# A message-passing layer on one core: the last group's scoring, the gate products on h, and 1/sqrt by square root and reciprocal

## The chip, the cores and the metric

The kernel runs on one core of a Trainium2 chip. The metric is the device time of one execution in microseconds (us), as the median of several runs. The engines have names of two kinds: PE is TensorE (PEld its weight loads), DVE is VectorE, ACT is ScalarE, POOL is GpSimd and SP is SyncE, which here only issues DMAs and counts semaphores. A trailing q (DVEq) is an engine's own instruction queue.

## The reference, cut to what matters

The inputs are 6250 nodes with 128 features, and 200000 edges sorted by their target node.

```python
h = relu(ln(x @ W1 + b1, g1, bt1))
h_src = h[row]                                   # row = source, col = target of an edge
ef = concatenate([h_src, h[col]], axis=1)
edge_weights = sigmoid(relu(ef @ We1 + be1) @ We2 + be2)[:, 0]
aggr = segment_sum(edge_weights[:, None] * h_src, col, num_segments=n)
gate = sigmoid(concatenate([h, aggr], axis=-1) @ Wg + bg)
h_new = gate * aggr + (1.0 - gate) * h
out = layernorm(x + ln(h_new, g2, bt2))          # the second one has no gain and no bias
```

## The kernel before, in words

The nodes lie in 49 blocks of 128. The first stage, up to about 75 us, computes h and two projections of it and stores them to tables in DRAM. Then 320 groups of 512 edges are worked off in a loop over rounds of 8. For each group GpSimd issues four indirect gathers of 128 rows each (line 897), which bring the source's projection and its h into a ring of 8 slots (`region`). A first part of the edges (72 further groups) takes another way, by counted slots and sums of chunks (`ps_chunk`, lines 586 to 613), in the same rounds.

Each group k goes through this chain: VectorE builds a onehot of the targets (515), TensorE spreads the targets' projection by it (531), VectorE adds the sources' part (`add_a`, 536) and scores the edges (541), which together are `score_group`; ScalarE takes the sigmoid (546) and weighs the transposed onehot with it (550, `weigh_group`); TensorE has transposed the onehot for it (519) and then sums the rows into `ps_sum`, one bank of PSUM (556, `sum_group`); VectorE adds this to `aggrT` (560, `add_group`, which first loads the group's first node into a register, 1556). `sum_group` waits for the `add_group` of the group before. The loop has a lag, so that behind it the last group has still to be scored and the last two to be summed.

Since the edges are sorted by target, blocks of nodes are finished during the loop. From the fourth round of units on, each round finishes a pair of blocks: gate products, a mix, statistics (`block_stats`), 1/sqrt of the variance by a bit trick and three Newton steps on VectorE (`newton_begun`, `newton_turns`, `newton_shift`, 14 small instructions that wait for one another by semaphores), and the normalisation on ScalarE (`norm`, 1067) as scale `rstd` and bias `shift`. A pair's second normalisation comes one round later, through the buffer `out_stage`, from which SyncE stores it (787); ScalarE writes the buffer again only when that store has landed (`pair_out`).

Behind the loop stand, in each engine's program: the second normalisation of the last pair (`last_pair`, and `pair_out(PAIRS + 1, ...)` on ScalarE); the last scores and sums; the two sums of chunks (1838); and a test (`any_more`) of a rare case that isn't taken here. Then `all_done` lets TensorE multiply the sums of the seven blocks that are left (four at the start, three at the end, `REST_BLOCKS`) with the gate's second weight half. These go through gate sigmoid (1130), product (1888), transposes (1391), mix (1892), statistics (1898, 1903), Newton, normalisation (ScalarE blocks 0 to 3 at 1067, VectorE the last three at 1916), gain and residual (1928, 1930), and once more statistics, Newton and normalisation. SyncE stores them by three DMAs (842, 845, 846).

The ScalarE side of the second normalisation of a pair in before:

```python
def pair_out(n, stored_n):
    act.wait_ge(pair_shift_set, n)
    act.wait_ge(pair_stored, stored_n)
    for t in range(2):
        last = norm(pair_norm, pair_y[:, t, :], out_stage[:, t, :], 2 + t)
    last.then_inc(pair_staged, 1)
```

The first stage normalises all 49 blocks with a square root on ScalarE (937), a reciprocal (1416) and a product (1418) on VectorE.

## Time and profile before

| | us |
|---|---|
| median of 3 runs | 1742.55 |
| lowest and highest run | 1740.26, 1744.26 |
| the profiled execution, own time | 1743.8 |
| its span in the trace | 1742.0 |
| POOL busy | 1252.4 (72%) |
| DVE busy | 1365.0 (78%) |
| PE busy | 1279.9 (73%) |
| ACT busy | 763.8 (44%) |
| mean granted clock of TensorE | 0.914 |

The shares are means over the whole span. The loop of the gathers lasts from 76.7 to 1700.3 us, and the change lies behind it, so the stretch from 1699 us to the end has to be read by itself. Times in the rows are counted from the span's start.

### The profile page before, as it was taken

The numbers are of one execution on the slowest core, as the hardware profiler recorded it, in microseconds if no ns is written. First come the engines' busy times: TensorE is split into PE (matmuls) and PEld (weight loads), VectorE is DVE, ScalarE is ACT, GpSimd is POOL, SyncE is SP. The second block draws the span as 40 slices with busy tenths as digits, with TensorE's granted clock in tenths as the row PEclk, the third lists the DMA queues.
The fourth block names the chain that finished last, engine by engine and source line by source line (L and its number), as shares of the span: only waits on it lengthen the run. The fifth ranks groups of instructions, "written<-read, shape, count | busy, mean of one in ns | idle before, by whom it ended". The sixth has DMA issues, their size and how long they took to land.

```text
span 1742.0 us, 49059 instructions
## 1 busy us (share of the span) xinstructions
PE 1279.9 (73%) x12092; PEld 1091.7 (63%) x12093; DVE 1365.0 (78%) x6529; ACT 763.8 (44%) x2505; POOL 1252.4 (72%) x1304
## 2 busy tenths in 40 slices
PE   6757777777777767497787777877768787777773
PEld 6735555555555555487777666767767676767662
DVE  7888988898888887486677777777777777877775
ACT  4632222222222223364454555545555554555552
POOL 3277777777777777777777777777777777777770
PEclk9979888988898888899998999999999999999996
DMA  6765555555555555666666666656666666666661
GB/s 168 207 207 153 150 152 153 153 150 151 153 153 151 148 152 153 184 193 180 177 184 193 188 181 182 183 178 184 189 191 181 182 184 179 184 194 187 183 179 38
DMA packets 224040, 297.40 MB, mean 171 GB/s; under 512 B 47110, under 2 KB 169946, under 8 KB 223806
## 3 DMA queue, kind: packets, MB, share of 16 engines
q0 software_dynamic: 61440, 167.85, 33.6%
q1 hardware_dynamic: 161568, 128.76, 25.9%
q10 hardware_dynamic: 992, 0.33, 0.1%
q8 instruction: 16, 0.26, 0.1%
q14 instruction: 24, 0.20, 0.0%
HBM read 280.48 MB, written 15.64 MB: 170 GB/s over the span
## 4 chain that ended last, share of the span: by engine, by line
POOL 46%; issue 20%; DVE 17%; PE 7%; DMA 6%; DVEq 2%; POOLq 1%; SPq 1%; ACT 1%; ACTq 0%
POOL region L897 46%; DMA region<-node_table,idx_stage 2%; PE psum L556 2%; DVE relu_dot L541 2%; DVE psum L536 2%; DVE parts L573 2%; PE psum L531 1%; DMA idx_stage<-src_idx 1%; DVE parts L572 1%; DVEq L1556 1%; DVE onehotT L515 1%; DMA parts<-slot_rows 1%; DVE rank L1593 1%; DVE xT L1572 1%; DVE xT L1591 1%
## 5 line engine op out<-in xcount | busy, mean ns | idle before, releaser
L897 POOL DMA_INDIRECT region<-node_table,idx_stage x1280 | 1233.0, 963 | 419.2 <-issue 414.2
L546 ACT ACTIVATE weight<-score,be_bc 128x4 f32<-128x4 f32 x321 | 95.5, 297 | 828.4 <-DVE relu_dot L541 817.0
L556 PE MATMUL psum<-weighted,region 128*128 128x128 f32 x2576 | 398.1, 303 | 5.7 <-ACT weighted L550 5.7
L531 PE MATMUL psum<-b_window,onehotT 128*128 128x128 bf16 x3840 | 293.2, 231 | 121.3 <-DVE onehotT L515 121.1
L550 ACT ACTIVATE weighted<-psum,weight 128x128 f32<-128x128 bf16 x1284 | 367.0, 368 | 24.3 <-PE psum L519 7.7
L556 PEld LDWEIGHTS psum<-weighted,region 128*128 128x128 f32 x2576 | 352.5, 212 | 6.0 <-ACT weighted L550 6.0
L531 PEld LDWEIGHTS psum<-b_window,onehotT 128*128 128x128 bf16 x3840 | 243.4, 104 | 143.6 <-DVE onehotT L515 138.9
L541 DVE SCALAR_TENSOR_TENSOR relu_dot<-psum,we_bc 128x128 bf16<-128x128 f32 x1284 | 296.6, 287 | 11.0
L536 DVE TENSOR_TENSOR psum<-psum,region 128x512 f32<-128x512 f32 x321 | 221.6, 690 | 55.3 <-SPq L739 53.0
L613 PE MATMUL psum<-parts 128*128 128x128 f32 x784 | 139.9, 303 | 143.7 <-DVE parts L607 143.0
L560 DVE TENSOR_TENSOR aggrT<-aggrT,psum 128x128 f32 x322 | 91.5, 284 | 169.5 <-issue 108.8
L613 PEld LDWEIGHTS psum<-parts 128*128 128x128 f32 x784 | 108.2, 200 | 168.8 <-issue 158.5
L586 PE MATMUL psum<-parts 128*128 128x256 bf16 x1176 | 203.7, 284 | 2.3 <-DVE parts L1636 1.2
L519 PE MATMUL psum<-ident_bf,onehotT 128*128 128x128 bf16 x1284 | 132.7, 229 | 51.4 <-ACT weighted L550 50.3
L578 PE MATMUL psum<-parts 128*128 128x500 bf16 (+1 forms) x300 | 100.2, 375 | 75.6 <-DVE parts L573 61.4
L519 PEld LDWEIGHTS psum<-ident_bf,onehotT 128*128 128x128 bf16 x1284 | 92.0, 103 | 73.0 <-ACT weighted L550 52.2
L588 PE MATMUL psum<-chunk_window,parts 128*128 128x128 bf16 x1176 | 136.4, 227 | 0.0
L515 DVE TENSOR_SCALAR onehotT<-node_bc,lane 128x512 bf16<-128x512 bf16 x320 | 119.7, 374 | 9.0 <-issue 7.7
L601 ACT ACTIVATE parts<-psum,unit_weight 128x128 f32<-128x128 f32 x392 | 122.8, 364 | 6.4
L573 DVE TENSOR_SCALAR parts<-iota_sb,place_f,xT 128x250 f32<-128x250 f32 (+1 forms) x300 | 122.1, 408 | 0.0
L586 PEld LDWEIGHTS psum<-parts 128*128 128x128 bf16 x1176 | 110.0, 102 | 17.1 <-issue 4.2
L578 PEld LDWEIGHTS psum<-parts 128*128 128x128 bf16 x300 | 30.3, 101 | 137.9 <-DVE parts L573 132.9
(186 smaller groups left out, 1463.7 us busy)
## 6 DMA issues: line engine op xcount, KB each, us to landing
node_bc<-node_rows SPq DMA_DIRECT2D x323, 128.0 KB
b_window<-b_table SPq DMA_DIRECT2D x323, 96.0 KB
parts<-slot_rows SPq DMA_DIRECT2D x50, 512.0 KB
region<-node_table,idx_stage POOLq DMA_INDIRECT x1280
parts<-node_table SPq DMA_DIRECT2D x50, 128.0 KB
b_table<-parts SPq DMA_DIRECT2D x7, 672.0 KB, 6.4
node_table<-h_all SPq DMA_DIRECT2D x7, 448.0 KB, 4.0
node_table<-aggrT SPq DMA_DIRECT2D x7, 448.0 KB, 3.0
```

The source lines that it names most:

```text
L515: return eng.tensor_scalar(onehotT[:, i, :, :].rearrange("p t n -> p (t n)"), node_bc[:, window, :], lane0[:, 0:1], None, ALU.is_equal)
L519: last = eng.transpose(ps_onehot[:, t, :], onehotT[:, i, t, :], ident_bf[:, :])
L531: last = eng.matmul(ps_z[i][:, t, :], onehotT[:, i, t, :], b_window[:, window, k, :], start=(k == 0), stop=(k == 2))
L536: return eng.tensor_tensor(ps_z[i], ps_z[i], ring_a(slot), ALU.add)
L541: last = eng.scalar_tensor_tensor(relu_dot[:, t, :], ps_z[i][:, t, :], 0.0, we2_bc[:, :], ALU.max, ALU.mult, accum_out=score[:, i, t:t + 1])
L550: last = eng.activation(weighted[:, i, t, :], of[:, t, :], ACT.Copy, scale=weight[:, i, t:t + 1])
L556: last = eng.matmul(ps_sum, ring[:, slot * TILES + t, D:2 * D], weighted[:, i, t, :], start=(t == 0), stop=(t == TILES - 1))
L573: return eng.tensor_scalar(at_tile_word[:, i, 0:SLOT_TILES[c]], iota_sb[:, 0:SLOT_TILES[c]], place_f[:, batch, 1, t:t + 1], lo_dl_word[:, ...
L586: eng.matmul(ps_unit[m % 2][:, t, :], onehot_row[:, u2, 0, c], block_parts[:, u2, k, :], start=(k == 0), stop=False)
L588: last = eng.matmul(ps_unit[m % 2][:, t, 0:D], onehot_row[:, u2, 1, c], chunk_window[:, chunk_of(tile), k, :], start=False, stop=(k == 2))
L613: last = eng.matmul(ps_chunk[:, chunk_of(2 * m + t), :], h_edge[:, m % 2, t, :], weighted_unit[:, m % 2, t, :], start=False, stop=True, sk ...
L897: pool.indirect_dma_start(out=ring[:, k * TILES + t, :], out_offset=None, in_=table[:, :], in_offset=bass.IndirectOffsetOnAxis(ap=idx_stag ...
```

## The change

The change has these parts. All but one act behind the last gather.

1. `last_pair` is gone from VectorE, `pair_out` of the last pair from ScalarE, and the store of `out_stage` behind the loop from SyncE. The last pair's second normalisation goes with that of the rest: its statistics are taken behind `all_done`, its mean and variance become columns 8 and 9 of `rest_norm`, ScalarE normalises it in place in `pair_y`, and SyncE stores it from there.
2. The two register loads of `chunk_node` stand ahead of the loops.
3. TensorE's products of the gate on h stand ahead of the last transposes and sums; before, they stood behind them.
4. 1/sqrt of the rest is a square root on ScalarE and a reciprocal on VectorE, with one load of the activation table behind the gate's sigmoids.
5. In the second round ScalarE normalises three blocks and VectorE four, neither waiting for the other, and SyncE stores in the order: last pair, the last three blocks by two DMAs, the first four.

```diff
-            sp.wait_ge(pair_staged, PAIRS + 1)
-            sp.dma_start(out_blocks[:, PAIR_BLOCK + 2 * PAIRS - 2:PAIR_BLOCK + 2 * PAIRS, :], out_stage).then_inc(pair_stored, 16)
...
             sp.wait_ge(out_set, 1)
-            sp.dma_start(rest_blocks(out_blocks, 0), rest_blocks(h_all, 0)).then_inc(stored, 16)
+            sp.dma_start(out_blocks[:, PAIR_BLOCK + 2 * PAIRS - 2:PAIR_BLOCK + 2 * PAIRS, :], pair_y).then_inc(stored, 16)
             b, n = REST_BLOCKS[1]
-            sp.wait_ge(out_set, 2)
+            sp.wait_ge(rest_step, REST_STEPS)
             sp.dma_start(out_blocks[:, b:BLOCKS - 1, :], h_all[:, b:BLOCKS - 1, :]).then_inc(stored, 16)
             sp.dma_start(out[(BLOCKS - 1) * P:N, :], h_all[0:LAST, BLOCKS - 1, :]).then_inc(stored, 16)
-            sp.wait_ge(stored, 16 * 3)
+            sp.wait_ge(out_set, 2)
+            sp.dma_start(rest_blocks(out_blocks, 0), rest_blocks(h_all, 0)).then_inc(stored, 16)
+            sp.wait_ge(stored, 16 * 4)
...
             h_out(HALVES * BLOCKS - 1, count)
-            pair_out(PAIRS + 1, 16 * (PAIRS + 1))
             weigh_group(lambda k: EDGE_GROUPS + k + LEAD, -1)
...
+            act.preload_act_table(ACT.Sqrt)
+
+            def rest_deviations(turn, n):
+                act.wait_ge(rest_mv_set, turn)
+                act.activation(rest_norm["sd"][:, 0:n], rest_norm["mv"][:, 0:n, 1], ACT.Sqrt, bias=eps[:, 0:1]).then_inc(rest_sd_set, 1)
+                act.wait_ge(rest_shift_set, turn)
+
             b, n = REST_BLOCKS[0]
-            act.wait_ge(rest_shift_set, 1)
+            rest_deviations(1, REST_N + 2)
             for t in range(n):
                 last = norm(rest_norm, h_all[:, b + t, :], h_all[:, b + t, :], t)
             last.then_inc(rest_normed, 1)
-            act.wait_ge(rest_shift_set, 2)
-            for t in range(n):
+            for t in range(2):
+                last = norm(rest_norm, pair_y[:, t, :], pair_y[:, t, :], REST_N + t)
+            last.then_inc(out_set, 1)
+            rest_deviations(2, REST_N)
+            for t in range(n - 1):
                 last = norm(rest_norm, h_all[:, b + t, :], h_all[:, b + t, :], t)
             last.then_inc(out_set, 1)
...
             sum_half(HALVES * BLOCKS - 1, count)
+            for i in range(2):
+                rest_gate(i, 0, hT_all)
             pe.wait_ge(weighted_set, EDGE_GROUPS - 2 + LEAD)
             transpose_onehotT(pe, (EDGE_GROUPS - 1) % 2).then_inc(onehot_psum, 1)
...
-            for i in range(2):
-                rest_gate(i, 0, hT_all)
             pe.wait_ge(all_done, 1)
...
+            chunk_node = [dve.value_load(chunk_first_int[0:1, c:c + 1], min_val=0, max_val=BIG) for c in range(CHUNKS)]
             dve.wait_ge(xb_set, STEPS)
             dve.memset(pair_y, 0.0).then_inc(pair_mixed, 1)
...
             onehot_half(HALVES * BLOCKS - 1, count, BLOCKS - 1)
-            last_pair(lambda c: PAIRS * PAIR_STEPS + c)
-            chunk_node = [dve.value_load(chunk_first_int[0:1, c:c + 1], min_val=0, max_val=BIG) for c in range(CHUNKS)]
             tail = lambda k: EDGE_GROUPS + k + LEAD
             score_group(tail, -1)
...
+            for t in range(2):
+                dve.bn_stats(stats[:, 0, t, :], pair_y[:, t, :])
...
-                last.then_inc(rest_step, 1)
-                dve.wait_ge(rest_step, step(2))
-                after = lambda c: step(2 + c)
-                newton_begun(rest_norm, rest_step, after)
-                newton_turns(rest_norm, rest_step, after, 0, NEWTON)
-                newton_shift(rest_norm, rest_step, after, rest_shift_set)
...
+                last.then_inc(rest_mv_set, 1)
+                dve.wait_ge(rest_sd_set, turn)
+                dve.reciprocal(rest_norm["rstd"][:, 0:n_all], rest_norm["sd"][:, 0:n_all]).then_inc(rest_step, 1)
+                dve.wait_ge(rest_step, step + 1)
+                dve.scalar_tensor_tensor(rest_norm["shift"][:, 0:n_all], rest_norm["mv"][:, 0:n_all, 0], -1.0, rest_norm["rstd"][:, 0:n_all], ALU.mult, ALU.mult).then_inc(rest_shift_set, 1)
...
-            rest_rstd(lambda c: 7 + LAST_STEPS + c)
-            dve.wait_ge(out_set, 1)
-            norm_last().then_inc(out_set, 1)
+            rest_rstd(2, 10)
+            norm_rest(own + [(before - 1, before - 1)])
```

How the change moves instructions is best seen in the engines' programs. Line numbers of the changed kernel are up to 13 higher. On TensorE, between the last products of the chunk part (613) and the end, before:

```order
L613 MATMUL psum<-parts 128x128 [waits h_edge_set,unit_onehot_set]
L613 MATMUL psum<-parts 128x128
L519 MATMUL psum<-ident_bf,onehotT 128x128 [waits weighted_set]
L519 MATMUL psum<-ident_bf,onehotT 128x128 x3
L556 MATMUL psum<-weighted,region 128x128 [waits aggr_set,weighted_set]
L556 MATMUL psum<-weighted,region 128x128 x3
...
L1381 MATMUL psum<-hT_all,wg_sb 128x512
L1381 MATMUL psum<-hT_all,wg_sb 128x384
L1381 MATMUL psum<-aggrT,wg_sb 128x512 [waits all_done]
L1381 MATMUL psum<-aggrT,wg_sb 128x384
```

The same place in the changed kernel:

```order
L616 MATMUL psum<-parts 128x128 [waits h_edge_set,unit_onehot_set]
L616 MATMUL psum<-parts 128x128
L1358 MATMUL psum<-hT_all,wg_sb 128x512
L1358 MATMUL psum<-hT_all,wg_sb 128x384
L522 MATMUL psum<-ident_bf,onehotT 128x128 [waits weighted_set]
L522 MATMUL psum<-ident_bf,onehotT 128x128 x3
L559 MATMUL psum<-weighted,region 128x128 [waits aggr_set,weighted_set]
L559 MATMUL psum<-weighted,region 128x128 x3
...
L1358 MATMUL psum<-aggrT,wg_sb 128x512 [waits all_done]
L1358 MATMUL psum<-aggrT,wg_sb 128x384
```

The two rows on `hT_all` have moved from behind the sums to ahead of the transposes. (The pair of rows of 556 or 559 stands twice, once for each of the last two groups.)

On VectorE, behind the loop, before (`xT` is the tensor in which the pair's small buffers lie):

```order
L607 TENSOR_TENSOR parts<-iota_sb,slots_dl 128x256 [waits unit_summed]
L1725 BN_STATS stats<-xT 128x6 x2
L1730 BN_AGGR xT<-stats 128x2 [waits pair_step]
...
L1752 SCALAR_TENSOR_TENSOR xT<-xT 128x4 [waits pair_step]
L1831 TENSOR_LOAD chunk_first_int
L1831 ISA x2
L1831 TENSOR_LOAD chunk_first_int
L1831 ISA x2
L536 TENSOR_TENSOR psum<-psum,region 128x512 [waits z_psum,groups_ready]
L541 SCALAR_TENSOR_TENSOR relu_dot,score<-psum,we_bc 128x128 [waits z_added]
```

The same place in the changed kernel:

```order
L610 TENSOR_TENSOR parts<-iota_sb,slots_dl 128x256 [waits unit_summed]
L539 TENSOR_TENSOR psum<-psum,region 128x512 [waits z_psum,groups_ready]
L544 SCALAR_TENSOR_TENSOR relu_dot,score<-psum,we_bc 128x128 [waits z_added]
L544 SCALAR_TENSOR_TENSOR relu_dot,score<-psum,we_bc 128x128 x3
L1565 TENSOR_LOAD first_row
```

Nothing stands any more between the last onehot of the chunk part and the last group's scores.

On ScalarE, from the gate's sigmoids to the end, in the changed kernel:

```order
L1129 ACTIVATE region<-psum,bg_col 128x512 [waits gate_psum]
L1129 ACTIVATE region<-psum,bg_col 128x384 [waits gate_psum]
L1130 ACT_TABLE_LOAD
L1134 ACTIVATE xT<-xT,eps 128x9 [waits rest_mv_set]
L1068 ACTIVATE h_all<-h_all,xT 128x128 [waits rest_shift_set]
L1068 ACTIVATE h_all<-h_all,xT 128x128 x3
L1068 ACTIVATE xT<-xT 128x128 x2
L1134 ACTIVATE xT<-xT,eps 128x7 [waits rest_mv_set]
L1068 ACTIVATE h_all<-h_all,xT 128x128 [waits rest_shift_set]
L1068 ACTIVATE h_all<-h_all,xT 128x128 x2
```

In before, the two sigmoids were followed by twice four normalisations of `h_all`, and there was no table load and no square root.

## Rows read from the trace of the kernel before

**Rows 1.** The page's costliest group; columns: busy us, mean ns, idle before.

```profile
L897 POOL DMA_INDIRECT region<-node_table,idx_stage x1280 | 1233.0, 963 | 419.2 <-issue 414.2
```

**Rows 2.** The chain that ended last, 1699 to 1721; start us, us, what.

```profile
...
1699.35 5.45 DMA region<-node_table,idx_stage
...
1707.56 3.12 DMA out_dram<-xT
...
1715.13 4.23 PE psum L1381 x6
```

**Rows 3.** Timeline 1709 to 1720; start us, us, instruction, [idle before].

```profile
1709.18 0.70 DVE L536 TENSOR_TENSOR psum<-psum,region 128x512 f32<-128x512 f32 x1 [1.34 <-issue]
1710.76 0.88 ACT L1067 ACTIVATE xT<-xT 128x128 f32<-128x128 f32 x2 [7.69 <-DMA out_dram<-xT]
1711.20 0.85 DVE L1838 SCALAR_TENSOR_TENSOR aggrT<-psum,chunk_ok,aggrT 128x128 f32 x2 [0.15 <-DVE aggrT L560]
1713.06 2.08 PE L556 MATMUL psum<-weighted,region 128*128 128x128 f32 x8 [5.72 <-ACT weighted L550]
1714.92 3.19 PE L1381 MATMUL psum<-hT_all,wg_sb 128*128 128x512 f32 x4
1715.26 0.29 DVE L560 TENSOR_TENSOR aggrT<-aggrT,psum 128x128 f32 x1 [3.22 <-PE psum L556]
1717.91 2.08 PE L1381 MATMUL psum<-aggrT,wg_sb 128*128 128x512 f32 x4
1719.38 1.23 ACT L1130 ACTIVATE region<-psum,bg_col 128x512 f32<-128x512 f32 x2 [6.38 <-PE psum L1381]
```

**Rows 4.** Windows of 2 us; column six is the granted clock.

```profile
...
1704.00:1706.00 2.00, 1.56 (x11) 1.55 (x12) 1.71 (x11) 0.00 (x0) 0.00 (x0) 0.77 0.02 4
...
1718.00:1720.00 2.00, 1.99 (x5) 0.63 (x3) 0.00 (x0) 0.62 (x1) 0.00 (x0) 0.82 0.00 0
```

**Rows 5.** Timeline of TensorE, 1700 to 1708.

```profile
1700.78 1.11 PE L556 MATMUL psum<-weighted,region 128*128 128x128 f32 x8
1704.44 0.71 PE L613 MATMUL psum<-parts 128*128 128x128 f32 x4 [2.11 <-DVE parts L607]
1704.99 0.54 PE L519 MATMUL psum<-ident_bf,onehotT 128*128 128x128 bf16 x4
1705.32 2.02 PE L556 MATMUL psum<-weighted,region 128*128 128x128 f32 x8
```

**Rows 6.** The semaphore instruction of line 1883 (VectorE's queue).

```profile
L1883 DVEq EVENT_SEMAPHORE  x1: 21/21/21, 1716.9 to 1716.9; - x1
```

**Rows 7.** Timeline: table load, the first normalisation, the rest's first Newton turn.

```profile
4.32 1.28 ACT L927 ACT_TABLE_LOAD   x1 [4.19 <-issue]
...
15.91 0.30 ACT L937 ACTIVATE sd<-mv,eps 128x7 f32<-128x7 f32 x1 [5.02 <-DVE mv L1411]
16.24 0.20 DVE L1416 RECIPROCAL rstd<-sd 128x7 f32<-128x7 f32 x1 [0.36 <-ACT sd L937]
16.48 0.17 DVE L1418 SCALAR_TENSOR_TENSOR shift<-mv,rstd 128x7 f32<-128x7 f32 x1
...
1724.22 0.58 DVE L1903 BATCH_NORM_AGGREGATE xT<-stats 128x2 f32<-128x6 f32 x7
...
1727.34 0.17 DVE L1752 SCALAR_TENSOR_TENSOR xT<-xT 128x7 f32<-128x7 f32 x1
```

**Rows 8.** Timeline of the end, 1735 to 1739.

```profile
1735.62 1.65 ACT L1067 ACTIVATE h_all<-h_all,xT 128x128 f32<-128x128 f32 x4 [6.44 <-DVE xT L1752]
...
1737.31 0.86 DVE L1916 TENSOR_SCALAR h_all<-h_all,xT 128x128 f32<-128x128 f32 x3 [1.72 <-ACT h_all L1067]
1737.36 0.41 SPq L842 DMA_DIRECT2D out_dram<-h_all  x1
...
1738.62 0.39 SPq L846 DMA_DIRECT2D out_dram<-h_all  x1
```

**Rows 9.** Window of 0.5 us at the end; last columns DMA share, GB/s.

```profile
...
1740.50:1741.00 0.50, 0.00 (x0) 0.00 (x0) 0.00 (x0) 0.00 (x0) 0.00 (x0) 0.50 0.14 43
```

More of the change, by code:

```diff
@@ L193, in norm_words @@
             names, held = ("var", "w", "t", "rstd", "shift"), {}
+            held["sd"] = carve(xT_flat, spare + 8 * n, [n], f32)
             for i, name in enumerate(names):
@@ L1374, in _ @@
                     transpose_pair(p + (PAIRS + 1))
-            def rest_gate(i, half, of):
-                n = REST_BLOCKS[i][1]
-                return pe.matmul(ps_rest_gate[i][:, 0:n * P], wg_sb[:, half, :], rest_columns(of, i), start=(half == 0), stop=(half == 1))
-            for i in range(2):
-                rest_gate(i, 0, hT_all)
             pe.wait_ge(all_done, 1)
@@ L1919, in _ @@
+            before = REST_BLOCKS[0][1]
+            own = [(before + t, REST_BLOCKS[1][0] + t) for t in range(REST_BLOCKS[1][1])]
             dve.wait_ge(rest_step, 2)
-            rest_rstd(lambda c: 2 + c)
-            norm_last().then_inc(rest_step, 1)
-            dve.wait_ge(rest_step, 3 + LAST_STEPS)
+            rest_rstd(1, 3)
+            norm_rest(own)
+            dve.wait_ge(rest_step, 5)
             for i in (1, 0):
```

60 lines of the change are left out of this document (27 added, 33 removed).

## The prediction

> **What bounds the kernel now.** I read the page's costly groups first, then the chain that ended last, and then the timeline of its last 43 us. GpSimd issues 1280 indirect gathers, 963 ns each, and its idle time is 419.2 us, of which 414.2 is its own issue time [rows 1]. So for 1280 x 1.29 us, nearly all of the span, nothing is worth anything that doesn't shorten a gather's issue. The change doesn't touch them. What it can gain lies behind the last gather, which was issued at 1699.35 and had landed at 1704.80 [rows 2]; the span ends at 1742.0.
>
> There the reader is to see four stretches. (1) VectorE starts to score the last group only at 1709.18, 4.4 us after its data landed, because an inverse square root of the last pair of blocks and two register loads (the 1.34 us of idle before it) stand ahead [rows 3]. (2) ScalarE couldn't have weighed it earlier than 1710.76 anyway: it waited 7.69 us for a store of an output buffer (issued at 1707.56, landed 3.12 us later), since it had to write that buffer first [rows 2, 3]. (3) TensorE sums the group from 1713.06 for 2.08 us, and runs the gate products on h and then on the sums, so that the first sigmoid of the gate starts at 1719.38 [rows 3]. (4) Two rounds of statistics and normalisation, then three stores, the last issued at 1738.62 [rows 7, 8].
>
> **The front: from the landing to the gate.** All of it hangs in one chain, so I run it again with the durations of the rows. The group's scoring can start at 1704.9 and takes what it took before: 1709.18 to 1710.85, 1.67 us, so it ends at 1706.6. The sigmoid of the scores ends at 1706.9. That is earlier than TensorE can use it. TensorE has just finished the products of line 613 (start 1704.44, the next group starts at 1704.99 [rows 5]). Now come the products on h, in the low clock: 1714.92 to 1717.91 before, so 2.99 us [rows 3], to about 1707.95. Then the transposes of the onehot (0.5 us) and the sum of the last group but one; in before these took from 1704.99 to 1707.34, 2.35 us [rows 5], so the sum ends at 1710.3. ScalarE's weighing starts when the transposes are done, 1708.5. Sigmoid and weighing together fill the 1.42 us between 1711.64, the end of the buffer's writing, and 1713.06 in before [rows 3], so the weighing is done before 1709.9: hidden.
>
> The last sum needs the one accumulator bank, so it waits for VectorE's add of the sum before it: 0.29 us plus about 0.1 of semaphores, 1710.7. It takes 2.08 us in the low clock [rows 3] and 1.11 in the full one [rows 5]. VectorE meanwhile adds the two chunk sums (0.15 idle and 0.85 busy [rows 3]), loads a register (half of the 1.34 us for two, 0.7), and is free at 1712.35. Last add, 0.29: 1712.65. From the end of that add to the semaphore that releases TensorE it took 1.35 us (1715.55 to 1716.9 [rows 3, 6]), which nothing covers now: 1714.0. Two passes of the gate on the sums, 0.43 us each in the full clock and 0.85 in the low one, with load and tail 1.25 or 2.0 us.
>
> Which clock? In before the clock was full until about 1705.1 (0.77 as the mean of 1704 to 1706, after 2.11 us without a matmul) and came back near 1718.7 (0.82 in 1718 to 1720), 5.7 us after TensorE had begun to work at 1713.06 [rows 3 to 5]. In the changed kernel TensorE works on without a long gap from 1704.44; 5.7 us later is 1710.1. I take that: the sum at 1710.7 and the gate are in the full clock, and the sigmoid starts at 1715.25 in place of 1719.38. **Gain 4.1 us.** If the clock stays low through the gate: the last sum ends at 1712.8, the add at 1713.15, the release is at 1714.5 and the sigmoid at 1716.5: 2.8 us. If it is full from the first sum on: 4.9 us. The two ends bound the term.
>
> **The two inverse square roots.** From the end of the aggregation (1724.80) to the end of the last small instruction (1727.51) it is 2.71 us, in 14 dependent operations on 7 columns [rows 7]. The replacement stands in the same trace, in the first stage of the kernel: square root on ScalarE at 15.91, reciprocal at 16.24, the product for the shift from 16.48 to 16.65, so 0.77 us with the hand-over [rows 7]. The gain is 1.92 us each time. In the first round two more aggregations (0.58 / 7 = 0.08 each) stand ahead: 1.75. **Together 3.67 us.** Nine columns in place of seven are no term: seven columns cost 0.17 us where all is fixed cost. The reciprocal's own cost could differ (0.15 either way). The two extra statistics of the last pair, 0.4 us, run while VectorE waits for the gate (4 us before, over 1 us still), and ScalarE's two extra normalisations (0.39 each) run beside the VectorE work of the second round, which lasts about 3.5 us. The store of that pair goes out in the middle; before, it was out of sight too.
>
> The square root needs another activation table. The load takes 1.28 us in this trace [rows 7]. ScalarE is free of gate sigmoids at 1720.61, its square root is wanted at about 1724.97, and both shift together, so 4.3 us cover it: cost nothing. It would cost its length only if it stood behind the wait for the statistics. The Trainium skill (ScalarE: Activation LUTs, section What ACT_TABLE_LOAD costs) speaks against such a switch: it puts a switch to another set at about 2.66 us with the drain. By that figure the cover is still 1.6 us too long to lose anything, so the sum stays the same.
>
> **The end.** Now ScalarE does four blocks, and VectorE waits for it (1.72 us idle) and does three [rows 8]. After, they work side by side: ScalarE three, VectorE four, ready some 1.1 to 1.3 us after the shift, where the last was ready 2.6 us after. But the stores bound this: the first store went out 1.74 us after the shift (1735.62 to 1737.36), and from 1740.5 to 1741 only 0.14 of the DMA engines moved data, 43 GB/s, so two engines out of 16 were still at the last, odd-sized store of 106 rows [rows 8, 9]. These two engines carry the same bytes in the new order, and I count their work from the first store: it goes out 1.05 us after the shift. **Gain 0.7 us**, between 0.3 (the 256 KB store, now last, ends later) and 1.3 (the ready time counts alone).
>
> **At nothing.** The two register loads (1.34 us) move ahead of a loop at about 741 us. They delay VectorE once; GpSimd is the bound there and hardly waits for a free slot, so I take 0, at most 1.3. The removed store of SyncE and its wait are off the path once the buffer isn't reused.
>
> **The sum.** 4.1 + 3.67 + 0.7 = 8.5 us off the profiled execution: 1742.0 to 1733.5 in span, 1743.8 to 1735.3 in its own time. The median of the runs is 1742.55, so 1734.1. The runs spread from 1740.26 to 1744.26, which I add as 1.5 us to either end.
>
> **The rivals.**
> - *The low clock outlasts the gate.* The products on h stand ahead of the sums, so TensorE's order costs what the early scoring gives. Front 2.8 us, and the transposes behind the gate up to 0.4 slower: 1735.8. For it: the clock's return is only known from one place. Against: TensorE has no gap of 2 us before the last sum.
> - *The clock is back by the first sum.* Front 4.9: 1733.3.
> - *The last store takes all of its gain.* The 256 KB store is issued last, about 2.0 us after the shift, before it was first; if its landing takes as long as the last one's before, the end gains 0.3 or less: 1734.5 to 1735.
> - *The change doesn't do what it says:* another condition holds the scoring up to 1708 or 1709, for example TensorE being asked for the same bank. The trace shows only the two loads ahead of it. Front 1 us: 1737.2; within 0.2% only if the table load is uncovered too.
> - *Slower.* The gathers' issue takes longer in the new build. At 1280 gathers, 9.3 ns each on 1290 eat the 8.5 us and 3.5 more, the point from which the kernel is slower; at 12 ns it is 1749. Against: GpSimd's instructions are the same, and the runs shown differ by 4.0 us, 3.1 ns each.
>
> **How the numbers follow.** My forecast has 0.60 with a range of its own of 1732.2 to 1736.2; the low clock 0.17, the early clock 0.12, the store within these; the scoring held up 0.07; slower or no change by the gathers 0.04. The range takes in both clocks, the bounds of the end (0.4 and 0.6), the loads and the spread: 1731.3 to 1737.3. About 0.2% (3.5 us) is what a measurement of this kernel tells from no change; all cases but the last, and part of the one before it, are faster by more: 0.93 faster, 0.05 same, 0.02 slower.
>
> **What would show it.** In the changed profile: the last scoring starts within 0.3 us of the landing; the products on h follow line 613's products at once, in the low clock; the first gate sigmoid starts about 10.4 us after the landing (14.6 before); from the aggregation to the shift 0.8 us, twice; the table load between sigmoid and square root, with idle time behind it; four VectorE blocks beside three of ScalarE; the last store lands 5 to 5.5 us after the shift (about 6 before). I am wrong if TensorE's sums start later than 1708.5, or if the store of 256 KB ends the span.

## The result, and the profile after

| | before | changed |
|---|---|---|
| median, us | 1743.12 (6 runs) | 1734.2 (6 runs) |
| lowest and highest run | 1740.26, 1745.82 | 1732.72, 1737.88 |
| the profiled execution, own time | 1743.8 | 1735.01 |
| its span | 1742.0 | 1733.2 |
| mean granted clock of TensorE | 0.914 | 0.91 |

The ratio is 0.9948, with an interval of 0.9938 to 0.9958: about 9 us less, between 7.3 and 10.8.

The page of the changed kernel first, its costliest group (busy us, mean ns, idle before):

```profile
L898 POOL DMA_INDIRECT region<-node_table,idx_stage x1280 | 1232.9, 963 | 422.3 <-issue 415.6
```

The gathers cost what they did [rows 1]: 963 ns each. So the difference has to lie behind the last of them. Here is the timeline of the changed kernel from there to the first gate sigmoid (columns as in rows 3):

```profile
1700.81 0.95 POOL L898 DMA_INDIRECT region<-node_table,idx_stage  x1 [0.30 <-issue]
...
1705.06 0.75 PE L616 MATMUL psum<-parts 128*128 128x128 f32 x4 [2.22 <-DVE parts L610]
1705.61 3.19 PE L1358 MATMUL psum<-hT_all,wg_sb 128*128 128x512 f32 x4
1706.19 0.70 DVE L539 TENSOR_TENSOR psum<-psum,region 128x512 f32<-128x512 f32 x1 [1.18 <-SPq L742]
1706.31 0.50 SPq L746 DMA_DIRECT2D idx_stage<-src_idx  x1
...
1709.02 1.11 PE L559 MATMUL psum<-weighted,region 128*128 128x128 f32 x8
...
1710.27 0.29 DVE L563 TENSOR_TENSOR aggrT<-aggrT,psum 128x128 f32 x1 [2.42 <-PE psum L559]
1710.71 1.13 PE L559 MATMUL psum<-weighted,region 128*128 128x128 f32 x8 [0.58 <-DVE aggrT L563]
1710.71 0.84 DVE L1838 SCALAR_TENSOR_TENSOR aggrT<-psum,chunk_ok,aggrT 128x128 f32 x2
1712.39 0.29 DVE L563 TENSOR_TENSOR aggrT<-aggrT,psum 128x128 f32 x1 [0.84 <-PE psum L559]
1714.13 1.77 PE L1358 MATMUL psum<-aggrT,wg_sb 128*128 128x512 f32 x4 [2.29 <-DVEq L1882]
...
1715.30 1.23 ACT L1129 ACTIVATE region<-psum,bg_col 128x512 f32<-128x512 f32 x2 [4.88 <-PE psum L1358]
```

SyncE's DMA of `idx_stage` waits for the gathers. In before it starts 0.18 us after the landing (1704.98 against 1704.80), and I take the landing from it with that distance in every kernel here, in this one 1706.13. VectorE scores 0.06 us later. Whole executions differ in when the last gather is issued: 1695.55 to 1700.81 in the fourteen profiles of this study, and 1.46 us later here than in before. So I compare by stretches, each from one event to the next:

| stretch, us | before | changed |
|---|---|---|
| last gather issued to landing | 5.45 | 5.32 |
| landing to first gate sigmoid | 14.58 | 9.17 |
| gate sigmoid to end of the first aggregation | 5.42 | 5.54 |
| aggregation to first normalisation on ScalarE | 2.74 | 0.83 |
| first normalisation to end of the second aggregation | 5.34 | 5.34 |
| aggregation to second normalisation | 2.74 | 0.81 |
| second normalisation to the end of the span | 6.38 | 5.38 |
| sum | 42.65 | 32.39 |

The stretches give 10.3 us, the medians 9. With the 1.46 us of the last gather taken off, the spans differ by the 8.8 us that they show.

TensorE's clock, from windows of 2 us of the changed kernel (the first number behind the five engines is the granted clock):

```profile
1704.00:1706.00 2.00, 0.94 (x5) 0.89 (x6) 0.62 (x2) 0.00 (x0) 0.00 (x0) 0.90 0.71 145
1706.00:1708.00 2.00, 2.00 (x4) 0.71 (x3) 1.63 (x9) 0.11 (x1) 0.00 (x0) 0.50 0.05 4
1708.00:1710.00 2.00, 2.00 (x14) 1.45 (x12) 0.00 (x0) 0.91 (x4) 0.00 (x0) 0.75 0.29 81
```

1.00 is 2.4 GHz and 0.50 is 1.2 GHz, so 0.75 means that the full clock was back at 1709.0, half way through the window; 0.90 puts the fall at 1705.6. The h products ran in the low level, both sums in the full one.

The changed kernel's timeline of the first inverse square root:

```profile
1716.54 1.28 ACT L1130 ACT_TABLE_LOAD   x1
...
1720.13 0.71 DVE L1906 BATCH_NORM_AGGREGATE xT<-stats 128x2 f32<-128x6 f32 x9
1720.88 0.30 ACT L1134 ACTIVATE xT<-xT,eps 128x9 f32<-128x9 f32 x1 [3.06 <-DVE xT L1906]
1721.21 0.21 DVE L1909 RECIPROCAL xT<-xT 128x9 f32<-128x9 f32 x1 [0.37 <-ACT xT L1134]
1721.46 0.17 DVE L1911 SCALAR_TENSOR_TENSOR xT<-xT 128x9 f32<-128x9 f32 x1
```

The operations are those of the first stage with nine columns for seven, at the same durations but for 0.01 us [rows 7]. The table load ends 3.06 us before the square root starts. The end, timeline and then two windows of 0.5 us (last columns DMA share, GB/s):

```profile
1727.70 1.11 DVE L1916 TENSOR_SCALAR h_all<-h_all,xT 128x128 f32<-128x128 f32 x4
1727.82 1.27 ACT L1068 ACTIVATE h_all<-h_all,xT 128x128 f32<-128x128 f32 x3 [0.47 <-DVE xT L1911]
1728.83 0.40 SPq L844 DMA_DIRECT2D out_dram<-h_all  x1
...
1729.68 0.41 SPq L847 DMA_DIRECT2D out_dram<-h_all  x1
```

```profile
1731.00:1731.50 0.50, 0.00 (x0) 0.00 (x0) 0.00 (x0) 0.00 (x0) 0.00 (x0) 0.50 0.96 284
...
1732.00:1732.50 0.50, 0.00 (x0) 0.00 (x0) 0.00 (x0) 0.00 (x0) 0.00 (x0) 0.50 0.12 36
```

VectorE and ScalarE normalise side by side, and the first store goes out 1.01 us after ScalarE's first normalisation (1.74 before [rows 8]). At the end two engines are again alone with the odd-sized store: 0.12 here, 0.14 before [rows 9].

### The profile page after: what moved, and what is told of

Its sections match the earlier page's. It is cut to its first block, busy times and chain, and to the rows that moved or that the text cites. A ratio compares the mean times of both kernels' runs of the same rounds, so it can differ in the third digit from the quotient of the medians.

```text
span 1733.2 us, 49022 instructions
## 1 busy us (share of the span) xinstructions
PE 1285.1 (74%) x12092; PEld 1099.9 (63%) x12093; DVE 1359.2 (78%) x6492; ACT 766.9 (44%) x2507; POOL 1252.4 (72%) x1304
## 4 chain that ended last, share of the span: by engine, by line
POOL 45%; issue 20%; DVE 18%; PE 6%; DMA 6%; DVEq 2%; SPq 1%; POOLq 1%; ACT 1%; ACTq 0%
POOL region L898 45%; DMA region<-node_table,idx_stage 3%; DVE relu_dot L544 3%; DVE psum L539 2%; PE psum L559 2%; DVE parts L576 2%; PE psum L534 1%; DMA idx_stage<-src_idx 1%; DVEq L1565 1%; DVE parts L575 1%; DVE onehotT L518 1%; DVE rank L1602 1%; DVE xT L1600 1%; DVE xT L1581 1%; DVE aggrT L563 1%
## 5 line engine op out<-in xcount | busy, mean ns | idle before, releaser
L898 POOL DMA_INDIRECT region<-node_table,idx_stage x1280 | 1232.9, 963 | 422.3 <-issue 415.6
L534 PE MATMUL psum<-b_window,onehotT 128*128 128x128 bf16 x3840 | 298.8, 233 | 122.2 <-DVE onehotT L518 122.0
L534 PEld LDWEIGHTS psum<-b_window,onehotT 128*128 128x128 bf16 x3840 | 248.8, 105 | 144.9 <-DVE onehotT L518 140.3
```

Of the source, the lines that this page charges most:

```text
L534: last = eng.matmul(ps_z[i][:, t, :], onehotT[:, i, t, :], b_window[:, window, k, :], start=(k == 0), stop=(k == 2))
L898: pool.indirect_dma_start(out=ring[:, k * TILES + t, :], out_offset=None, in_=table[:, :], in_offset=bass.IndirectOffsetOnAxis(ap=idx_stag ...
```

## The experiments

Medians stand beside those of the kernel before on the same chip; kernels from different chips are compared by their ratio to it.

### Where the front's 5.4 us come from

The kernel before shows two waits that end at about the same time: VectorE's late scoring, and ScalarE's wait for the store of its output buffer [rows 2, 3]. The first two kernels take away one each, the third both. In **e1_scores_first** VectorE scores first:

```diff
-            last_pair(lambda c: PAIRS * PAIR_STEPS + c)
-            chunk_node = [...]
             tail = lambda k: EDGE_GROUPS + k + LEAD
             score_group(tail, -1)
+            last_pair(lambda c: PAIRS * PAIR_STEPS + c)
+            chunk_node = [...]
```

> The kernel before, with one edit: VectorE scores the last group ahead of the last pair's inverse square root and the two register loads; ScalarE still writes the store's buffer ahead of the weighing. Measured is the tail, from the start of the last gather's issue to the end of the span (before 42.65 us in its profile, after 32.39). Theory A (two waits stand in parallel, and the buffer's landing releases ScalarE at 1710.76 by itself): the scoring starts about 4 us earlier after the landing, the weighing doesn't; tail 42.0 to 42.9, median within 1 us of before. Theory B (VectorE's order alone was the bound): tail about 38.5, 4 us faster.

Measured: 1743.45 us (11 runs) against 1743.55, ratio 1.0002 [0.9993, 1.0010]. The scoring starts 0.06 us after the landing, the gate sigmoid 14.35 us after it (14.58 before). So theory A held. The timeline of e1 shows why:

```profile
1708.10 0.88 ACT L1067 ACTIVATE xT<-xT 128x128 f32<-128x128 f32 x2 [6.92 <-DMA out_dram<-xT]
...
1709.20 1.14 ACT L550 ACTIVATE weighted<-psum,weight 128x128 f32<-128x128 bf16 x4
```

The scores are ready early, and ScalarE still sits 6.92 us in front of the buffer. In **e2_weigh_first** ScalarE weighs first:

```diff
-            pair_out(PAIRS + 1, 16 * (PAIRS + 1))
             weigh_group(lambda k: EDGE_GROUPS + k + LEAD, -1)
+            pair_out(PAIRS + 1, 16 * (PAIRS + 1))
```

> The kernel before, with one edit: ScalarE weighs the last group ahead of the writing of the store's buffer; VectorE's order is the old one. Theory A: scores end at 1710.85 as before, so the weighing starts 0.65 us earlier, tail 42.0. Theory C (the 7.69 us wait for the buffer is the bound, and by itself worth what the change gains at the front): tail 38 to 39.

Measured: 1742.75 us (12 runs), 0.9999 [0.9991, 1.0008]; the sigmoid 12.89 us after the landing. ScalarE no longer waits for the store, but VectorE scores 4.05 us after the landing. The one profile looks 1.7 us better: its last sum starts 7.27 us after the landing in place of 8.26, of which 0.65 is what theory A gave to the order and 0.33 that the scoring was sooner, and the other 0.7 lies between that start and the sigmoid, where the products on h and on the sums took 4.36 us in place of 5.07 because the clock was back sooner. Twelve runs do not show any of it, so theory A holds and theory C is out. **e9_both_first** makes both edits:

> The kernel before with both waits of the last group taken away together: VectorE scores it ahead of the last pair's inverse square root, and ScalarE weighs it ahead of writing the output buffer. Alone, either left the time where it was. Theory A (two waits in parallel, and the front is worth something only when both are gone): the scoring starts within 0.3 us of the last landing, the weighing ends some 2 us later, the last sum starts 3 to 4 us earlier against the landing than in the kernel before, and the first gate sigmoid comes 11 to 12.5 us after the landing in place of 14.58; span and median 2.0 to 3.5 us under the kernel before, ratio 0.998 to 0.9988. Theory B (something else in the kernel before holds the front too, for instance the last pair's 14 small instructions, which now stand ahead of the last two adds, so that the wait only moves on to VectorE): the sigmoid comes 13.5 us or more after the landing and the ratio is 0.9992 to 1.0005.

Measured: 1739.76 us (11 runs) against 1741.29, 0.9992 [0.9983, 1.0001], the sigmoid 13.18 us after the landing: between the two theories in size, and by mechanism the second. Its timeline:

```profile
1706.55 1.14 ACT L550 ACTIVATE weighted<-psum,weight 128x128 f32<-128x128 bf16 x4
...
1709.48 0.16 DVE L1752 SCALAR_TENSOR_TENSOR xT<-xT 128x4 f32<-128x4 f32 x1
1710.39 0.88 ACT L1067 ACTIVATE xT<-xT 128x128 f32<-128x128 f32 x2 [2.70 <-DMA out_dram<-xT]
1711.56 0.29 DVE L560 TENSOR_TENSOR aggrT<-aggrT,psum 128x128 f32 x1 [1.92 <-issue]
1711.99 2.04 PE L556 MATMUL psum<-weighted,region 128*128 128x128 f32 x8 [5.71 <-DVE aggrT L560]
```

The group is weighed at 1707.7, and then TensorE stands 5.71 us. It needs the accumulator bank, whose content VectorE adds only at 1711.56, behind the last pair's inverse square root (to 1709.64) and three register loads (1.92 us). By then the clock is low again: the sum takes 2.04 us. Each reordering only moves the wait. What pays is what the change did: `last_pair` and two loads leave VectorE's queue, and the buffer with its wait leaves ScalarE's. No run takes only these out of the kernel before. The nearest is e3, next: the changed kernel without its new place for the products on h.

### The place of the h products

**e3_h_behind** is the changed kernel with the products on h behind the sums, as in before:

```diff
             sum_half(HALVES * BLOCKS - 1, count)
-            for i in range(2):
-                rest_gate(i, 0, hT_all)
...
+            for i in range(2):
+                rest_gate(i, 0, hT_all)
             pe.wait_ge(all_done, 1)
```

> The changed kernel with the gate's products on h put back behind the last sums. Theory A (the products ahead fill TensorE so that its clock is back for the last sum and the gate; without them the clock stays low, as in before): the first sum of the two ends about 1.3 us earlier, the last sum and the gate run in the low clock, the first gate sigmoid comes 1.0 us later after the landing than in the changed kernel (9.2 us there), tail 33.0 to 33.8. Theory B (the products stand in the way of transposes and sums, 3 us of TensorE's time at the wrong place): the sigmoid comes 1 to 2 us earlier, tail 30.5 to 31.5.

Measured: 1733.96 us (6 runs), 0.9949 [0.9936, 0.9962]; landing to sigmoid 8.88 us. Neither theory's size came, and the place is worth nothing that shows. Timeline and windows of e3:

```profile
1708.52 1.16 PE L559 MATMUL psum<-weighted,region 128*128 128x128 f32 x8 [2.36 <-ACT weighted L553]
1709.81 0.29 DVE L563 TENSOR_TENSOR aggrT<-aggrT,psum 128x128 f32 x1 [1.66 <-PE psum L559]
1709.97 2.71 PE L1358 MATMUL psum<-hT_all,wg_sb 128*128 128x512 f32 x3 [0.29 <-issue]
```

```profile
1707.80:1709.80 2.00, 1.16 (x8) 0.97 (x8) 0.35 (x1) 0.67 (x3) 0.00 (x0) 0.94 0.48 141
1709.80:1711.80 2.00, 1.83 (x2) 0.84 (x3) 0.49 (x2) 0.00 (x0) 0.00 (x0) 0.50 0.16 47
1711.80:1713.80 2.00, 2.00 (x5) 1.05 (x4) 0.28 (x2) 0.00 (x0) 0.00 (x0) 0.70 0.03 8
```

The last sum starts 3.28 us after the landing (4.58 in the changed kernel) and is in the full clock. But TensorE stood 2.36 us before it, and the h products behind it meet the low clock from 1709.6 to 1713.0. Ahead of the sums they delay the sum; behind them they delay the gate. In these two profiles, what one order gives, the other gives back. **e4_h_between** puts the products between the two sums, where TensorE waits for VectorE and ScalarE anyway:

```diff
-            for k in (-2, -1):
-                sum_group(lambda k: EDGE_GROUPS + k + LEAD, k)
+            sum_group(lambda k: EDGE_GROUPS + k + LEAD, -2)
+            for i in range(2):
+                rest_gate(i, 0, hT_all)
+            sum_group(lambda k: EDGE_GROUPS + k + LEAD, -1)
```

> The changed kernel with the gate's products on h between the last but one and the last sum. VectorE's add, the two chunk adds and the register load then run beside these products. Theory A: the clock comes back as in the changed kernel, since TensorE has no long gap, and the first gate sigmoid comes about 1.0 us earlier (8.2 us after the landing); tail 31.4, median 1 us under the changed kernel. Theory B of the last run says the same or slightly better than products behind (tail 31). If neither holds, because the last sum waits for the products in the low clock, tail 32.4 to 33.

Measured: 1736.07 us (5 runs, 1731.29 to 1736.76), 0.9956 [0.9943, 0.9970]; landing to sigmoid 8.46 us where theory A had 8.2, with the clock full throughout in the profile. The scoring starts only 1.00 us after the landing here, because VectorE still has the chunk part's onehot (line 610, 1703.73) to make when the rows land at 1703.06. The medians do not tell it from the changed kernel, and the 1 us that was expected does not show.

### The inverse square root and the table

**e5_newton** is the changed kernel with the bit trick and Newton on nine columns in place of square root, reciprocal and table load:

```diff
-            act.preload_act_table(ACT.Sqrt)
...
-                dve.wait_ge(rest_sd_set, turn)
-                dve.reciprocal(...)
...
+                newton_begun(rest_norm, rest_newton, after)
+                newton_turns(rest_norm, rest_newton, after, 0, NEWTON)
+                newton_shift(rest_norm, rest_newton, after, rest_shift_set)
```

> The changed kernel with the 14 small Newton instructions on VectorE in place of square root, reciprocal and table load (nine columns in the first round, again nine in the second). Theory A: from the end of the aggregation to the end of the shift 2.7 us in place of 0.8, twice; tail 36.2 (changed kernel 32.4), median 3.8 us above the changed kernel, so about 1738. Theory B (part of the Newton time would be hidden beside ScalarE or the stores, the chain isn't the bound everywhere): median at most 2 us above, near 1736.

Measured: 1734.53 us (5 runs) against 1741.02, 0.9962 [0.9948, 0.9975]. From aggregation to normalisation 2.76 us, twice, where the changed kernel has 0.83 and 0.81, so 3.88 us in the profile. The ratio is 0.0014 higher than the changed kernel's, 2.4 us, on another chip and with intervals of over 2 us on either: it agrees in sign, and doesn't contradict the size. Closer is the comparison on its own chip: e6 and e7 below ran there too, at 1732.48 and 1732.32 us, 2.1 and 2.2 us under e5. By their profiles they lose 0.8 and 1.3 us of their own against the changed kernel, so e5 would stand some 2.9 to 3.5 us above it. That is an estimate, and nearer to theory A's 3.8 than to theory B's 2.

**e7_table_late** moves the table load behind the wait for the first statistics:

```diff
-            act.preload_act_table(ACT.Sqrt)
...
                 act.wait_ge(rest_mv_set, turn)
+                if turn == 1:
+                    act.preload_act_table(ACT.Sqrt)
```

> The changed kernel with the load of the activation table moved behind ScalarE's wait for the first round's statistics, so that nothing covers it. Theory A (the instruction's 1.28 us is all it costs): from the end of the first aggregation to the shift 2.1 us in place of 0.8, tail 33.7, median 1.3 us above the changed kernel. Theory B (a switch of the set costs 2.66 us, as the Trainium skill, page ScalarE: Activation LUTs, section What ACT_TABLE_LOAD costs, says): 3.45 us and tail 35.0.

Its timeline:

```profile
1715.23 0.71 DVE L1906 BATCH_NORM_AGGREGATE xT<-stats 128x2 f32<-128x6 f32 x9
1715.96 1.28 ACT L1133 ACT_TABLE_LOAD   x1 [4.32 <-DVE xT L1906]
1717.26 0.30 ACT L1134 ACTIVATE xT<-xT,eps 128x9 f32<-128x9 f32 x1
1717.60 0.21 DVE L1909 RECIPROCAL xT<-xT 128x9 f32<-128x9 f32 x1 [1.65 <-ACT xT L1134]
```

From the aggregation's end (1715.94) to the normalisation (1718.05) it is 2.11 us in place of 0.83: uncovered, the load costs 1.28 us, its own length, as theory A had it. The median, 1732.32 us (0.9954 [0.9940, 0.9967]), can't show so little. The Trainium skill (ScalarE: Activation LUTs, section What ACT_TABLE_LOAD costs) gives about 1283 ns for the load, which these rows confirm, and a drain of about 1380 ns more, which they do not show. ScalarE had been idle for 4.32 us here, so there may have been nothing to drain. In the changed kernel the load starts at 1716.54, 0.01 us behind the end of the last sigmoid, and lasts 1.28 us too; what follows it there is covered. No run puts the load uncovered behind work of ScalarE.

### The end

**e6_old_end** gives the changed kernel the end of before: ScalarE four blocks, VectorE three behind a wait for them, the 256 KB store first.

```diff
+            sp.wait_ge(out_set, 2)
+            sp.dma_start(rest_blocks(out_blocks, 0), rest_blocks(h_all, 0)).then_inc(stored, 16)
             sp.wait_ge(rest_step, REST_STEPS)
...
-            for t in range(n - 1):
+            for t in range(n):
...
-            norm_rest(own + [(before - 1, before - 1)])
+            dve.wait_ge(out_set, 2)
+            norm_rest(own)
```

> The changed kernel with the second round's end of before: ScalarE normalises four blocks, VectorE waits for it and does three, and SyncE stores the first four blocks first and the 106 rows last. Theory A (side by side and stores sooner, worth what the two profiles differ by from the last shift to the end of the span, 6.41 against 5.42 us): 6.4 us from the last shift to the end, tail 33.4, median 1 us above the changed kernel. Theory B (two DMA engines with the 106 rows bound the end whatever stands ahead of them, so only the start of the first store counts): 6.1 us, tail 33.1.

Measured: 1732.48 us (5 runs), 0.9949 [0.9935, 0.9962]; from the second normalisation to the end 6.15 us in place of 5.38. So in the profile this part is worth 0.8 us, nearer to theory B's 6.1 than to A's 6.4. The median doesn't show it: its ratio is that of the changed kernel, 0.9948, within 0.0001. Timeline of e6:

```profile
1725.15 1.65 ACT L1068 ACTIVATE h_all<-h_all,xT 128x128 f32<-128x128 f32 x4 [0.47 <-DVE xT L1911]
1726.83 0.40 SPq L844 DMA_DIRECT2D out_dram<-h_all  x1
1726.84 0.86 DVE L1916 TENSOR_SCALAR h_all<-h_all,xT 128x128 f32<-128x128 f32 x3 [1.72 <-ACT h_all L1068]
```

The first store goes out 1.68 us after the normalisation's start, 0.67 later than in the changed kernel, which is nearly all of the 0.77.

The tails of e5, e6 and e7 as wholes are 37.24, 33.86 and 32.46 us, where 36.2, 33.1 to 33.4 and 33.7 were expected. Most of the difference lies ahead of the first aggregation, where the instructions are the changed kernel's in all three: from the last gather's issue to its landing it took 5.44, 6.18 and 5.04 us, and the front, from the landing to the first gate sigmoid, took 9.89, 8.36 and 7.60 us, against 9.17 in the changed kernel's first profile and 8.80 in its second (e11). So one and the same front scatters by 2.3 us, and by 1.7 us (13.76 to 15.43) if it is followed to the end of the first aggregation. In the first profile and e5 the low clock lay on the products on h; in e7 and e11 it lay on the gate products and the transposes behind them. A front of another kernel that is 1 us shorter in one profile shows nothing by that alone.

### A better version: the register loads

In the chain of the changed kernel that ended last, this stands between the end of the last add (1712.69) and the semaphore that frees TensorE (start us, us, what):

```profile
1712.83 0.31 DVEq L1846
1713.14 0.04 issue
1713.17 0.19 DVEq L1846
...
1713.52 0.54 issue
1714.06 0.03 DVEq L1882
```

Line 1846 loads the register of `any_more`, and the test of it is a branch: 1.37 us from add to release, 1.44 to TensorE's next product. **e8_loads_early** has e4's order, and this load and those of the last two groups' first nodes stand ahead of the last scoring:

```diff
             tail = lambda k: EDGE_GROUPS + k + LEAD
+            last_first = [dve.value_load(...) for k in (-2, -1)]
+            any_more = dve.value_load(most_more[0:1, 0:1], min_val=0, max_val=BLOCKS)
...
             score_group(tail, -1)
-            add_group(tail, -2, GROUPS - 2)
+            add_last(-2)
```

> The version with the products on h between the two last sums, and VectorE's three register loads (first nodes of the last two groups and the flag of the rare case) moved to the wait ahead of the last scoring. Theory A: the 0.6 us of the flag's load between the last add and the release of TensorE go (1.6 to about 1.0 us), the load ahead of the last add was hidden there; tail 31.0 to 31.4 in place of 31.7, median 1 to 1.5 us under the changed kernel. Theory B (the loads hold up the scoring by more than its slack of about 1 us): tail 32 or more.

Measured: 1728.8 us (5 runs, 1728.5 to 1730.45), 0.9933 [0.9919, 0.9946], 12.2 us under the kernel before on that chip. From the last add to TensorE's next product it is 0.82 us, and the tail is 31.35 us, as theory A had it. The front isn't at its best in this profile: the scoring starts 1.23 us after the landing, behind the loads, and the sigmoid 8.14 us after it. **e10_loads_alone** is the changed kernel with the loads moved and the h products where the change has them:

> The changed kernel with only VectorE's three register loads (first node of the last two groups, and the test of the rare case) moved ahead of the last scoring. Theory A (the add-to-release stretch on VectorE is register load plus branch, on the path): that stretch falls from 1.35-1.45 us to about 0.8, the first load before the last add is hidden as well; 0.6 to 1.2 us under the changed kernel's profile in the segments, ratio to the kernel before about 0.0005 lower (0.994 to 0.9945). Theory B (the loads delay the scoring by as much as they give, since they stand between the last onehot and the landing): the segments from the landing to the gate sigmoid sum to the same 9.2 us within 0.3, ratio 0.9945 to 0.9952. If the gain of the version with loads early and h products between the sums (0.9933) came from the products' place, this kernel shows none of it.

Measured: 1731.92 us (5 runs) against 1741.29, 0.9942 [0.9929, 0.9956]. The scoring starts 0.58 us after the landing, since the loads now stand ahead of it, TensorE goes on 0.82 us after the add, and the sigmoid 7.42 us after the landing (9.17 in the changed kernel). Of these 1.75 us, 0.8 are the clock, full in this profile: its h products took 1.67 us, not 3.19, so the last sum starts 3.80 us after the landing and not 4.58. The last add (0.36) and the release (0.63) make the rest; these two are on the queue of VectorE and don't hang on the clock. Theory A holds for the release and for the ratio. The loads' delay of the scoring is real and smaller than what they give.

To compare without the chips between, the changed kernel and e8's version ran once more side by side, as **e11_changed_again** and **e12_between_loads_again**:

> The changed kernel itself once more, on the chip of the run beside it, so that the two compare without the difference between chips. Both theories: 0.9940 to 0.9955 of the kernel before; from the last landing to the first gate sigmoid 8.3 to 9.6 us, by where TensorE's clock stands; the stretches behind the gate as before it: 0.8 us from either aggregation to its normalisation, 5.4 us from the second shift to the end.

> The version with the h products between the two last sums and VectorE's three register loads ahead of the last scoring, beside the changed kernel on the same chip. Theory A (what it gave over the changed kernel, 0.9933 against 0.9948 to the kernel before, is real: 0.6 us at the release, 0.3 to 0.7 at the last add, and the wait of the last scoring hidden behind TensorE's sums): 1.5 to 3 us under the changed kernel in the median, landing to gate sigmoid 6.9 to 7.8 us. Theory B (it was the scatter of executions): the medians lie within 1 us, and the landing to the sigmoid takes 8.3 us or more.

Measured: the changed kernel 1732.35 us, 0.9951 [0.9937, 0.9965], landing to sigmoid 8.80 us; e8's version 1730.96 us, 0.9944 [0.9931, 0.9958], landing to sigmoid 7.02 us. The medians differ by 1.4 us, between the two theories; the stretch differs by 1.8, within the first. But half of that is again the clock. TensorE's products on the sums start 6.69 us after the landing in e11 and 5.86 in e12, 0.8 us apart; the rest is that they ran in the low level in e11. Its timeline, to be held against the 1.77 and, for the transposes, 1.01 us of the changed kernel's first profile:

```profile
1709.86 3.35 PE L1358 MATMUL psum<-aggrT,wg_sb 128*128 128x512 f32 x4 [2.25 <-DVEq L1882]
1713.44 1.94 PE L1400 MATMUL psum<-ident,region 128*128 128x128 f32 x7 [0.23 <-DVE region L1889]
```

Timeline of e12:

```profile
1704.40 0.70 DVE L539 TENSOR_TENSOR psum<-psum,region 128x512 f32<-128x512 f32 x1 [1.55 <-SPq L742]
...
1704.62 1.67 PE L1358 MATMUL psum<-hT_all,wg_sb 128*128 128x512 f32 x4
...
1708.97 0.29 DVE L563 TENSOR_TENSOR aggrT<-aggrT,psum 128x128 f32 x1 [1.71 <-PE psum L559]
1710.08 1.77 PE L1358 MATMUL psum<-aggrT,wg_sb 128*128 128x512 f32 x4 [1.30 <-DVEq L1889]
```

The h products run in the full clock beside the scoring, and TensorE goes on at 1710.08, 0.82 us after the last add. The three ratios of kernels with early loads (0.9933, 0.9942, 0.9944) lie below every ratio without them (0.9948 to 0.9962); the intervals overlap, so it is the three together, and the stretches, that speak. Of the stretches only the one from the last add to TensorE's next product is clear of the scatter: 0.82 us in all three profiles with early loads, and 1.43 to 1.46 in the six in which the gate products wait for the add without them (the changed kernel, e4, e5, e6, e7, e11). The front as a whole is less clear, since e7's, without early loads, took 7.60 us to the sigmoid; up to the end of the first aggregation it is 12.56, 12.96 and 13.68 us with early loads and 13.76 to 15.43 without. This is the version to keep, by an estimated 1 to 2 us, which no pair of medians here puts clear of noise.

## Why the prediction was right, step by step

The forecast was 1734.1 us for the median and 1733.5 for the span; 1734.2 and 1733.2 were measured. The mechanism held. That the span came so close is luck in part: the front and the end gained 1.6 us more in the profile than was worked out, and the last gather was issued 1.46 us later in that execution than in before, which hid it.

**The bound.** Right: the gathers' mean is 963 ns in both. The rival by the gathers' issue is out.

**The front** was predicted at 4.1 us and measured at 5.4. The mechanism was right: the scoring starts with the landing, the chain goes on by TensorE's h products and VectorE's adds. The term was mis-sized at one step, the one that says of the clock "5.7 us later is 1710.1". Told from the landing, predicted and measured: h products end at 3.15 and 2.67; the first sum ends at 5.5 and 4.0; its add ends at 5.9 and 4.4; the last add ends at 7.85 and 6.56; the sigmoid starts at 10.45 and 9.17. Everything behind the first add took 4.55 as worked out, 4.74 as measured. So the error lies ahead of it, in two parts. The clock was back 3.9 us after TensorE's start at 1705.06, not 5.7 us, so transposes and first sum took 1.33 us in place of 2.35: 1.0 us. That is the rival of the early clock, priced at 4.9; the one in which the low clock outlasts the gate, and the one in which something else holds up the scoring, are out. The rest, 0.5 us, is that TensorE reached the h products sooner against the landing (line 616 starts 1.07 us before it, 613 only 0.36 before it in the kernel before). The sum was made from one execution's phase between the chunk part and the gathers, and that phase moves: in e4 the same products start 1.14 us after the landing. Nor is the clock's place fixed: in e7 and e11 the same h products and sums ran at their full-clock times, and the low level came on the gate. All five profiles of this front put the sigmoid 7.60 to 9.89 us after the landing, under the 10.45.

One of its signs of being wrong needs reading. It named TensorE's sums starting later than 1708.5, and the first of the two started at 1709.02. The time was meant for a landing at 1704.80 and the landing came at 1706.13: told from the landing it is 2.89 us, under the 3.7 that 1708.5 stands for. The sign of the sigmoid, about 10.4 us after the landing, failed by 1.3 us, as above.

What the order on TensorE is worth, the prediction did not price apart. e3 does: the h products' place is worth nothing that shows. The front's gain comes from the two queues that the last pair left; e1, e2 and e9 show that neither, nor both by reordering, gives it. This also corrects how the two waits read: the prediction named ScalarE's wait as the second one, but with both moved away a third stood behind them (e9), the last add but one behind the last pair.

**The inverse square roots**: 3.67 predicted; 1.91 + 1.93 less 0.12 for two more aggregations is 3.72. The rows of the first stage were the right price, and e5 gives back 3.88 in its profile when it is undone. **The table load** at nothing: right, with 3.06 us of cover left, and 1.28 us where e7 takes the cover away.

**The end**: 0.7 predicted, 1.0 between the two profiles, 0.8 by e6. The store of 256 KB did not end the span: in the last window with traffic only a share of 0.12 of the DMA engines was at work, as with the odd-sized store alone in before. That rival is out.

**The moved loads** at nothing: the idle time of POOL went from 419.2 to 422.3 us, of which issue 415.6, and in the changed kernel VectorE stands idle for 0.85 us ahead of the memset behind the two loads, where before had no such gap. None of it shows in the end: the last gather is issued at 1698.1 us in the mean both of the ten profiles with the loads moved and of the four without. But its place scatters by 5 us over the executions, so a cost of up to 1 us can't be excluded.

**The sum**: the profiles give 10.3 us, the forecast was 8.5, the medians give 9. About 1 us of the profiles' gain isn't in the medians. The profile of before had the longest stretch behind the last gather among the four kernels with the old inverse square root and the old end (40.89 to 42.65 us), and the state of the clock in the front differs from execution to execution. That fits, but it wasn't measured apart.

## What to carry to other kernels

When the last thing to wait for is overtaken by small work in two engines' queues, look for all of the waits that end together: here each one alone was worth nothing that the medians show, and reordering both only moved the wait to a third place. Take such work out of the tail (fold it into a later step that runs anyway) rather than behind the urgent step. A dependent chain of small VectorE operations on a few columns costs about 0.2 us a link, so a square root and a reciprocal beat 14 of them if the table load has cover; and register loads and branches between the last add and the semaphore that frees another engine are worth moving first.

## What the runs showed of the hardware

TensorE's clock at a given place of the same program differs between executions. In one profile of the changed kernel the low stretch lay on the h products, in the other (e11) on the gate products and the transposes behind them; in e3 it lay from 1709.6 to 1713.0, with TensorE at work for nearly all of it; in e4 and e12 the h products, both sums and the gate products all ran at their full-clock times. A forecast of this front from one profile's clock carries 1 us of error and more: the same instructions took 7.60 to 9.89 us over five profiles. The instruction that releases another engine can be late by the issuing engine's own queue: 0.31 + 0.19 us for a register load and 0.54 us of issue before the semaphore instruction, none of it busy time of VectorE.
